# Unread matmuls ahead of every score tile of an attention's first unit, and behind the join of its first maxima

## The diff under test

In unit 0 of every attention an unread matmul stands ahead of each of the twelve score tiles instead of four of them, and four more stand between the join of unit 0's maxima and the first score tile. They write the bank that the first score tile writes next. That is 12 more matmuls in each attention, 60 in all.

```diff
@@ def scores(u, k):
                 if k == 0:
                     pe.wait_ge(max_added, u + 1)
                 emptied(place_of_tile(n))
-                if u == 0 and k % 3 == 1:
+                if u == 0:
                     spin(core, 1, ring_bank(place_of_tile(n)))
                 for kt in PIECES[k // HPC][0]:
                     col, _ = PLACE[kt]
@@ def _(pe):
             maxima(1, 0)
             maxima(1, 1)
             join_maxima(0)
+            spin(core, 4, ring_bank(1))
             for u in range(UNITS + 1):
                 for quarter in range(QUARTERS):
                     groups, folded = early(u, quarter), u == UNITS - 1 and fold is not None
```

## What the kernel has to compute

```python
def _dense_path(x, wq, wk, wv, wo, ...):
    q = (x @ wq).reshape(b, s, H, hd)
    k = (x @ wk).reshape(b, s, H, hd)
    v = (x @ wv).reshape(b, s, H, hd)
    scores = jnp.einsum('bqhd,bkhd->bhqk', q, k) / np.sqrt(hd).astype(np.float32)
    causal = jnp.tril(jnp.ones((s, s), bool))
    scores = jnp.where(causal, scores, jnp.finfo(scores.dtype).min)
    attn = jax.nn.softmax(scores, axis=-1)
    o = jnp.einsum('bhqk,bkhd->bqhd', attn, v).reshape(b, s, d)
...
for l in range(N_LAYERS):
    h = rmsnorm(x, n1[l])
    qkv = h @ Wqkv[l].T + bqkv[l]
    q, k, v = jnp.split(qkv, 3, axis=-1)
    q = apply_rope(split_heads(q, H), cos, sin)
    k = apply_rope(split_heads(k, H), cos, sin)
    v = split_heads(v, H)
    o = merge_heads(sdpa(q, k, v, causal_bias)) @ Wo[l].T + bo[l]
    x = x + o
```

## Where the time went without the edit

| | |
|---|---|
| time, median of 3 runs | 1579.41 us (1578.84 to 1587.02) |
| time of the profiled execution | 1586.43 us |
| its span | 1584.7 us |
| mean granted clock of TensorE | 0.938 |
| TensorE (PE) busy | 1405.0 us, 89% |
| VectorE (DVE) busy | 931.1 us, 59% |
| ScalarE (ACT) busy | 738.8 us, 47% |
| GpSimd (POOL) busy | 156.4 us, 10% |

### Profiler output for the unedited kernel

The page is one execution under the profiler, slowest core; times in us unless marked ns, Lnnn a source line. Parts: engine busy times, 40 slices in busy tenths (PEclk is TensorE's granted clock), DMA queues, the critical chain, the costliest instruction groups (busy, mean ns, idle before and its releaser), DMA issues. The chain is left out here.

```text
span 1584.7 us, 28163 instructions
## 1 busy us (share of the span) xinstructions
PE 1405.0 (89%) x11109; PEld 839.6 (53%) x11111; DVE 931.1 (59%) x2376; ACT 738.8 (47%) x1524; POOL 156.4 (10%) x216
## 2 busy tenths in 40 slices
PE   5799888899899888998899878997869899997998
PEld 4444454556444544444444553445435577775776
DVE  4557564654667636666457645567454577775333
ACT  2458322322468435664358434574333466664221
POOL 1213000200013200222012200222000000000000
PEclk9989999999979998799979999599989899998999
DMA  2100002000000000000000000000010200000000
GB/s 108 72 10 3 1 1 80 25 36 1 1 21 2 1 20 21 2 1 19 1 22 2 1 19 21 1 2 15 4 55 1 109 1 1 1 2 1 1 1 14
DMA packets 5594, 27.74 MB, mean 18 GB/s; under 512 B 672, under 2 KB 3040, under 8 KB 4704
## 3 DMA queue, kind: packets, MB, share of 16 engines
q1 hardware_dynamic: 5472, 25.98, 4.5%
HBM read 25.46 MB, written 0.52 MB: 16 GB/s over the span
## 5 line engine op out<-in xcount | busy, mean ns | idle before, releaser
L652 DVE TENSOR_REDUCE minus_max<-ps 128x2 f16<-128x1024 f32 (+2 forms) x320 | 253.6, 827 | 120.8 <-PE ps L642 120.7
L999 ACT ACTIVATE scratch<-ps 128x512 f32<-128x512 f32 (+1 forms) x480 | 229.1, 535 | 87.6 <-PE ps L899 84.8
L163 PE MATMUL ps<-pick 128*128 128x512 f16 x486 | 144.2, 414 | 45.3 <-PEq L80 15.4
L972 POOL TENSOR_SCALAR_AFFINE_SELECT scratch<-scratch 128x512 f32<-128x512 f32 x160 | 99.5, 634 | 659.3 <-ACT scratch L999 659.3
L1145 PEld LDWEIGHTS ps<-weights,hidden 128*128 128x128 f32 x1216 | 143.6, 192 | 28.3 <-issue 23.4
L899 PE MATMUL ps<-stacks 32*128 32x512 f16 (+3 forms) x640 | 150.2, 333 | 3.7 <-ACT stacks L985 3.4
L1145 PE MATMUL ps<-weights,hidden 128*128 128x128 f32 x1216 | 144.2, 275 | 3.9 <-DVE hidden L1198 3.9
L913 PE MATMUL ps<-scratch,stacks 128*32 128x256 f32 (+2 forms) x1600 | 139.8, 434 | 0.0
L1198 DVE TENSOR_TENSOR hidden<-hidden,ps 128x512 f32<-128x512 f32 x88 | 60.3, 687 | 100.6 <-ACT hidden L1178 100.2
L1178 ACT ACTIVATE hidden<-ps 128x512 f32<-128x512 f32 x88 | 52.5, 597 | 141.0 <-PE ps L1124 141.0
L642 PEld LDWEIGHTS ps<-row_masks 32*128 32x128 bf16 x2560 | 99.7, 103 | 21.4 <-issue 7.6
(11 more groups left out here) (285 smaller groups left out, 2338.5 us busy)
## 6 DMA issues: line engine op xcount, KB each, us to landing
weights<-in_l3f SPq DMA_DIRECT2D x1, 4184.0 KB, 12.3
weights<-in_l2a SPq DMA_DIRECT2D x5, 707.5 KB, 4.0
weights<-in_l1f SPq DMA_DIRECT2D x1, 3076.0 KB, 10.2
weights<-in_l2b SPq DMA_DIRECT2D x4, 768.5 KB, 4.3
weights<-in_l0f SPq DMA_DIRECT2D x1, 2756.0 KB, 9.1
weights<-in_l3x SPq DMA_DIRECT2D x1, 2126.0 KB, 8.2
weights<-in_l0x SPq DMA_DIRECT2D x1, 2114.0 KB, 10.9
weights<-in_l2f SPq DMA_DIRECT2D x1, 1616.5 KB, 6.8
```

The source lines that it names most:

```text
L163: core.nc.tensor.matmul(core.ps[:, SPIN_BANK, :] if bank is None else bank, left, right, start=True, stop=True)
L652: return core.nc.vector.tensor_reduce(core.minus_max[:, u % 2, i, first:first + HROWS + 1:HROWS], banks[:, :, 0:(i + 1) * P], AX.X, ALU.ma ...
L972: nc.gpsimd.affine_select(diagonal, diagonal, pattern=[[0, HPC], [1, P]], compare_op=ALU.is_ge, fill=0.0, base=0, channel_multiplier=-1).t ...
L999: nc.scalar.activation(core.head_probs[:, (u % 2) * HPC + k % HPC, at:at + w], ring_bank(place_of_tile(n))[:, 0:w], ACT.Exp, scale=float(H ...
```

## Measured

Faster: a run takes 1.5% less time than it did.

| | before | after |
|---|---|---|
| time, median | 1583.22 us (1578.84 to 1587.61, 4 runs) | 1559.09 us (1558.14 to 1561.08, 4 runs) |
| ratio | | 0.985, 95% interval 0.9802 to 0.9897 |
| span of the profiled execution | 1584.7 us | 1559.4 us |
| mean granted clock | 0.938 | 0.97 |

The windows of the kernel after, which answer to the four long windows and the two short ones of the earlier trace rows, come first: the five attentions from first to last join (98.52 is the one ahead of the layers), then unit 0 and a steady unit of the third layer. The columns are those of the earlier trace rows.

The account below looks back on a forecast made before the run. The prediction took TensorE to bound the self-attentions, with the granted clock as the target: 27.3 us won less 4.5 us for added matmuls makes 22.8 us, 1579.4 - 22.8 = 1556.6 us, predicted as 1557 us, range 1547 to 1580 us.

Parts of the forecast that it names:

- That low clock, not work, set what could be won: Four layers' self-attentions: time above seven units at full clock, 55.2 us, is lost to the low clock, 36.3 us in all.
- That the second layer would give nothing back: Second layer's attention: gaps ahead of it stay, so none of its 9.0 us low-clock loss is counted as won.
- The price of the added matmuls: Twelve unread matmuls per attention, 2.4 us, partly in TensorE's idle time: 0.9 us a time lost, 4.5 us over five.
- a base that was too high: A layer's attention at full clock: seven units of 7.88 us each, 55.2 us.
- What the attentions give and what reaches the end: Low-clock loss in the attentions is all on the path; 27.3 - 4.5 = 22.8 us less for the kernel.
- the 27.3 us counted for three layers: Attentions of all layers but the second: unit 0 without gaps keeps the full clock, giving back 27.3 us.
- The reason given for the clock: Unit 0 of each attention: now without gaps, it keeps the full clock in three layers, 27.3 us.
- The way to the other side: Attention entry: the unchanged 1.13 us gap loses the clock, added matmuls cost some 3 us each attention, about 1594 us; slower: 0.08.

## Afterwards

### Why the prediction was right in its sum, and which steps of it missed

The main cause of the gain is that the four unread matmuls behind the join of unit 0's maxima keep TensorE busy where it had waited 0.69 us for ScalarE's copy. The granted clock then no longer drops to half speed for long stretches of the attention: its mean in the five attentions was 0.75 to 0.94 before, 0.91 to 0.97 with these four alone, and 1.00 with the whole change. With these four alone the kernel took 1558.12 us (ratio 0.9847) against 1559.09 us (0.985) for the whole change. With the same four at the entry of the attention, the gap open, it took 1576.41 us (0.9968). With the eight ahead of the tiles alone it took 1576.38 us (0.9951), in ten runs from 1563.11 to 1585.24 us. With all twelve in place but 32 columns wide it took 1589.17 us (1.0041).

**That low clock, not work, set what could be won: right.** The prediction read the loss as the time of seven units above seven times 7.88 us. After the change a unit still takes 7.88 us once the second is over, all five attentions run at a clock of 1.00, and the four layers' go from 257.03 to 224.89 us.

**That the second layer would give nothing back: wrong, by about 8 us.** The prediction put this layer's loss down to gaps ahead of the attention that the change leaves open. They are the same as in the other layers. This is the timeline of the kernel before in that layer:

```profile
623.74 0.59 PE L163 MATMUL ps<-pick 128*128 128x512 f16 x2 [1.13 <-PEq L80]
...
625.95 0.60 PE L899 MATMUL ps<-stacks 32*128 32x512 f16 x1 [0.69 <-ACT stacks L985]
```

1.13 and 0.69 us, as in the third layer; the first tile already takes 0.60 us, so that the clock fell in or right behind the second gap. In the third layer it fell some 3 us behind it: the mean clock is 1.00 from 809.50 to 810.00 us and 0.66 in the half microsecond after. The same code with the same gaps loses its clock sooner or later and for a longer or shorter time, and this was one draw of it. After the change that attention takes 56.23 us instead of 64.15.

**The price of the added matmuls: too low, with a base that was too high.** The prediction counted 0.9 us an attention, from 2.4 us of matmuls less part of unit 0's idle time. An attention at full clock without them takes 54.82 us (the one ahead of the layers, in the trace with four more matmuls at the entry instead) and with them 56.22 us, which is 1.40 us, 7.0 us over five. All of it comes from the eight ahead of tiles: with the eight alone an attention at full clock takes 56.22 us too. The base hid most of this: seven times the steady 7.88 us makes 55.2 us, 0.4 us above those 54.82, since at full clock unit 0 takes only 7.30 us (99.63 to 106.93 us in that trace). From 55.2 to 56.22 us it is 1.0 us.

**What the attentions give and what reaches the end: a term was missing.** At full clock without added matmuls five attentions would take 5 x 54.82 = 274.1 us. Before they took 314.2 us, so the low clock cost 40.1 us, where the prediction had 36.3 us for four. The change returned all of it and paid 7.0 us: 33.1 us less. But the rest of the kernel took 1278.3 us instead of 1270.5, and those 7.8 us were not in the sum. Predicted were 22.8 us less; the spans differ by 25.3 us and the medians by 24.1 us. That the sum came out close is luck. The clock gave back 12.8 us more than the 27.3 us counted for three layers: 9.3 in the second layer, 2.4 in the attention ahead of the layers, and 1.1 from the base that was too high. Against it stand 2.5 us more for the added matmuls and the 7.8 us outside, so that 2.5 us are left.

The 7.8 us come at least in part from the clock too, which unchanged code loses in other places. These two windows hold the same work, the first 35 us or so behind the attention ahead of the layers, before and after:

```profile
core 0: us, PE busy (x) PEld busy (x) DVE busy (x) ACT busy (x) POOL busy (x), PEclk, DMA share, GB/s
155.94:190.74 34.80, 27.13 (x198) 14.20 (x197) 15.48 (x52) 15.46 (x30) 3.50 (x6) 1.00 0.00 1
...
154.74:192.64 37.90, 30.23 (x195) 15.38 (x194) 15.48 (x51) 15.47 (x30) 3.50 (x6) 0.91 0.00 1
```

They differ by 3.1 us. Behind the last attention the mean clock is 0.95 instead of 0.96, and that stretch takes 3.4 us more. Outside the attentions the kernels of the experiments took between 1269.1 us (the twelve at 32 columns) and 1280.7 us (the four at the entry, whose 0.9 us a time fall into this sum), and 1272.7 us with the four behind the join alone. So this part moves by several microseconds when the work ahead of it shifts. Whether the 7.8 us would be the same in another execution was not tried.

**The reason given for the clock: half right.** The prediction held that unit 0 must be without gaps. It need not: with the four behind the join alone, TensorE is busy for only 6.14 of unit 0's 7.48 us. The clock still falls in each attention then, but for a shorter time, and the five sum to 285.5 us, against 281.1 us for the whole change. The two come out even at the end, since in these two traces the rest took 1272.7 us with the four alone and 1278.3 us with the whole change. A fairly busy unit 0 does matter: with the four behind the join and none ahead of tiles the kernel took 1567.68 us (0.9914). And with the eight ahead of tiles and the gap open, the fastest of ten executions kept a clock of 1.00 in four of the five attentions, though the median, 1576.38 us, gained little.

The Trainium skill, in TensorE: Matmul & The Clock Gate, section Part 1: The HAM clock gate, says that "the default state is throttled, and activity releases the throttle". By that rule the runs agree in part: the twelve added matmuls gave 0.985 at 512 columns and 1.0041 at 32. The kernel before differs from it where TensorE was busy for all of 28.00 us at a clock of 0.50, and there the measurement decides. The same page, section A second HAM failure mode, tells of a kernel whose clock swings because TensorE idles briefly but often between groups of matmuls. The trace of the kernel before agrees: with gaps of 1.13 and 0.69 us, and some 0.4 us between tiles, the clock fell in all five attentions. The same two gaps did not always bring it down: with four more matmuls at the entry the attention ahead of the layers kept 1.00 over both.

**The way to the other side** was that the 1.13 us gap at the entry brings the clock down by itself. It did not come about: that gap is unchanged, and the clock in all five attentions is 1.00.

What stays open is why the clock returns early in one case and late in another. How much of the result each of the four matmuls carries is open too; fewer than four were not tried, nor were narrow ones in the gap alone.

### What to carry to other kernels

Where the granted clock falls at the start of a stage, list the waits ahead of the fall and fill them one at a time. Here four matmuls in the 0.69 us wait gave 0.9847, and the same four at the attention's entry, where TensorE did not wait, gave 0.9968. In the wait they cost nothing (an attention at full clock takes 56.22 us with and without them), while the eight ahead of tiles cost 1.40 us an attention and brought nothing more at the end (1559.09 against 1558.12 us). Fill with wide matmuls: the same twelve at 32 columns gained nothing (1.0041). Take the full-clock time of a stage from an execution that had it throughout, and allow several microseconds for unchanged code that loses its clock elsewhere once its start is shifted.

### What the runs showed of the hardware that was not expected

Once fallen, the clock stayed at half speed although TensorE was busy without a pause. This is a window of the kernel before, in the last layer:

```profile
core 0: us, PE busy (x) PEld busy (x) DVE busy (x) ACT busy (x) POOL busy (x), PEclk, DMA share, GB/s
997.00:1025.00 28.00, 28.00 (x317) 12.56 (x313) 14.75 (x22) 14.76 (x31) 5.61 (x9) 0.50 0.01 2
```

28 us at half clock with TensorE busy for all 28.00 us, in work that in the kernel after, from 978.41 us on, runs at 1.00. So in this stretch full busy time, as the trace counts it, did not bring the clock back, and a short fall and a long one can't be told apart by it: the fall of about 10 us with the four behind the join alone was busy for 9.79 of 9.90 us. The price of a fall is set by how late the clock returns: in the attentions of the kernel before it was 2.4 us at the least (57.19 - 54.82) and 12.6 us at the most (67.43 - 54.82).

The other surprise is the spread that the clock brings. With the eight ahead of tiles alone, ten runs of one kernel took 1563.11 to 1585.24 us; with the four behind the join alone, four runs took 1555.78 to 1559.82 us.
